# Leaving out repeated scale spreads and zero matmuls in a fused mLSTM-attention and FFN kernel

## What was changed

Both tables are emptied. The 57 repeated spreads and the 24 zero matmuls are not issued; the 16 spreads that signal, every tick, every other instruction and every other wait stay. `keep_busy` is not called any more, and with it goes its wait on a constant.

```diff
 FILL = {
-    (7, 0): 14, (15, 0): 10,
 }
-AGAIN = {1: 4, 2: 4, 3: 1, 7: 4, 8: 6, 9: 3, 10: 10, 11: 8, 12: 11, 13: 6}
+AGAIN = {}
```

## What the kernel has to compute

```python
x = x + mlstm(_layernorm(x), ctx, ctx, igate_w, igate_b, fgate_w, fgate_b, ln_scale)   # 8 heads of 64, causal
x = x + ffn(_layernorm(x), ...)

def ffn(x):                                   # per core: 1024 rows, 512 columns; F = 2048, groups of 128
    h = layernorm(x) * ln_gamma + ln_beta
    w1 = (fc1_q - 128) * scales1[group]       # 512 x 2048
    y = silu(h @ w1 + fc1_bias)
    w2 = (fc2_q - 128) * scales2[group]       # 2048 x 512: 16 groups of 128 rows, 512 scales each
    return x + 0.5 * (y @ w2 + fc2_bias)
```

## The kernel as it stood

| | before |
|---|---|
| median of 3 runs | 277.13 us (276.88 to 277.17) |
| the profiled execution | 277.27 us |
| its span, slowest core | 275.5 us (cores: 273.6 to 275.5) |
| mean granted TensorE clock by core | 0.999 to 1.000 |
| TensorE matmuls busy | 262.2 us, 95% |
| VectorE busy | 201.2 us, 73% |
| repeated spreads (L1084) | 57 matmuls, 40.9 to 65.1 us |
| zero matmuls (L959) | 24, 14 from 111.5 us and 10 from 172.0 us |

### Profiler output for the unedited kernel

How to read it: one execution, slowest core, us unless ns; L and a number is a source line. 1 busy time by engine, 2 the same in 40 slices (tenths; PEclk the granted TensorE clock), 3 DMA queues, 4 the chain that set the end, 5 groups by cost and what they waited for, 6 DMA issues and landing times.

```text
span 275.5 us, 4947 instructions; the slowest of 8 cores (273.6 to 275.5 us)
## 1 busy us (share of the span) xinstructions
PE 262.2 (95%) x1774; PEld 220.4 (80%) x1774; DVE 201.2 (73%) x491; ACT 172.6 (63%) x286; POOL 113.7 (41%) x136
## 2 busy tenths in 40 slices
PE   6899999998999996999999997999999999999995
PEld 5586867887888874789889785888898888888883
DVE  2758799898776899757886859659959767755652
ACT  1533577859978478695758588963675674536340
POOL 6410323732989853453654621604418130231110
PEclk9999999999999999999999999999999999999999
DMA  6999997300000000000170000000210000100002
GB/s 172 248 310 270 312 281 228 117 2 1 0 24 16 2 0 0 4 0 2 38 191 3 1 2 0 0 2 0 79 39 0 0 2 0 71 9 0 4 0 76
DMA packets 15390, 17.27 MB, mean 63 GB/s; under 512 B 884, under 2 KB 11252, under 8 KB 15366
## 3 DMA queue, kind: packets, MB, share of 16 engines
q1 hardware_dynamic: 15078, 16.65, 20.7%
q10 hardware_dynamic: 288, 0.31, 0.4%
HBM read 14.86 MB, written 2.10 MB: 62 GB/s over the span
## 4 chain that ended last, share of the span: by engine, by line
PE 60%; DVE 19%; issue 6%; DVEq 6%; POOL 4%; DMA 2%; ACT 2%; POOLq 0%
PE ZZ L1009 25%; PE YY L982 16%; DVE ybuf L683 5%; PE SA L1183 3%; PE SC L1161 2%; DMA xr<-x 2%; PE SC L1018 2%; PE SC L1135 2%; PE SC L1026 2%; DVE g_r L718 1%; PE YY L953 1%; PE SA L1192 1%; DVE xr L943 1%; DVE w_raw L934 1%; DVEq L710 1%
## 5 line engine op out<-in xcount | busy, mean ns | idle before, releaser
L683 DVE SCALAR_TENSOR_TENSOR ybuf<-YY,ccol,ybuf 128x256 f32<-128x256 f32 x192 | 83.7, 477 | 27.6 <-PE YY L982 24.3
L982 PE MATMUL YY<-hhi,w 128*128 128x256 f32 x256 | 68.9, 291 | 5.2 <-DVE ybuf L683 5.1
L982 PE MATMUL YY<-hlo,w 128*128 128x256 f32 x256 | 65.7, 280 | 0.0
L517 ACT ACTIVATE ybuf<-YY,ccol 128x256 f32<-128x256 f32 x64 | 32.7, 562 | 51.8 <-PE YY L982 51.6
L982 PEld LDWEIGHTS YY<-hhi,w 128*128 128x128 f32 x256 | 48.1, 188 | 13.4 <-DVE ybuf L683 8.4
L418 POOL TENSOR_TENSOR ylo<-yfull,yhi 128x512 fp32r<-128x512 f32 x22 | 28.5, 1298 | 61.5 <-ACT yhi L532 61.5
L1009 PE MATMUL ZZ<-w2h,yhi 128*128 128x512 f32 x128 | 51.4, 402 | 0.2 <-POOL ylo L418 0.2
L982 PEld LDWEIGHTS YY<-hlo,w 128*128 128x128 f32 x256 | 48.1, 188 | 4.1
L1009 PE MATMUL ZZ<-w2h,ylo 128*128 128x512 f32 x128 | 50.6, 395 | 0.0
L1009 PE MATMUL ZZ<-w2l,yhi 128*128 128x512 f32 x128 | 50.1, 392 | 0.0
L1009 PEld LDWEIGHTS ZZ<-w2h,ylo 128*128 128x128 f32 x128 | 24.0, 188 | 5.5
(11 more groups left out here) (143 smaller groups left out, 440.9 us busy)
## 6 DMA issues: line engine op xcount, KB each, us to landing
w_raw<-q SPq DMA_DIRECT2D x16, 512.0 KB, 11.3
kT<-ctxT SPq DMA_DIRECT2D x4, 512.0 KB, 6.4
vaug<-ctx SPq DMA_DIRECT2D x8, 256.0 KB, 5.6
out<-xr SPq DMA_DIRECT2D x8, 256.0 KB, 2.1
xr<-x SPq DMA_DIRECT2D x7, 256.0 KB, 10.7
xr<-x ACTq DMA_DIRECT2D x1, 256.0 KB, 5.9
staged<-gate_wT SPq DMA_DIRECT2D x1, 96.0 KB
ccol<-cols ACTq DMA_DIRECT2D x1, 44.0 KB, 5.9
```

The source lines that it names most:

```text
L517: last = act.activation(ybuf[:, u % 2, js], ypsum[0][:, js], ACT.Identity, bias=b1c[:, j:j + 1], scale=s1c[:, j:j + 1])
L683: last = dve.scalar_tensor_tensor(out=acc, in0=ypsum[k % 2][:, js], scalar=s1c[:, k * NJ + j:k * NJ + j + 1], in1=acc, op0=ALU.mult, op1=A ...
L982: last = pe.matmul(ypsum[k % 2][:, js], w1[:, k, j * P:(j + 1) * P], ht[:, n % 2, k, :], start=ht is hhi, stop=ht is hlo)
```

## Forecast, written ahead of the run

VectorE was taken to set the pace where the repeats stand, TensorE from 70 us on. Less 0.6 us for repeats, plus 0.5 and 2.6 us for the low clock, 277.1 became 279.6 us, range 276.2 to 283.0.

## On the chip

The kernel now needs 2.8% more time.

The changed kernel takes 284.56 us, the median of 4 runs (284.21 to 285.73), against 277.08 us: the ratio is 1.0278, 95% interval 1.0249 to 1.0308. It is slower by 7.5 us. The profiled execution took 284.54 us, with a span of 282.7 us on core 3. Of all executions told of here, one, of the kernel without its nine early repeats, took 294.32 us with the four cores of one die at a granted clock of 0.90; it counts in no ratio.

What follows compares the result with a forecast made beforehand.

Steps and rivals of the forecast that it cites:

- The direction and the first fall: From 52 to 66 us TensorE, working about a third of the time, falls to 1.2 GHz; slower overall, chance 0.63.
- The size of the first fall: Feeding VectorE more slowly costs about 0.5 us; TensorE's recovery from 70 us on costs 2.6 us.
- the bound of 3.1 us: From 70 us on, TensorE's recovery costs at most about half of 6.3 us, 3.1 us; 2.6 us was taken.
- What the repeats themselves cost: Six repeats holding back a spread before 65.54 us, and a little at 51 to 55 us: 0.6 us given back.
- The two later gaps: Near 112 and 172 us: zero matmuls give nothing back; no fall counted, though falls could add up to 3 us each.

## Review

### Why the prediction was wrong

The measured cause: without the fill matmuls TensorE's clock falls to its half level, on the slowest core three times, and the stretches in which TensorE then sets the pace run at half speed. With the repeated spreads alone left out the kernel took 281.52 us, with the zero matmuls alone left out 281.51 us, against 277.00 us, and each time the granted clock was low only in and behind the place that had lost its matmuls. That the low clock costs the time, and not the missing instructions, is shown near 180 us: five cores had the low clock there and three did not; core 3 needed 4.06 us from one matmul to another, core 5 needed 2.51 us, and before the change core 3 needed 2.50 us.

- **The direction and the first fall.** The prediction said that VectorE sets the pace from 51 to 66 us, that the repeats there are mostly free, and that without them the clock falls to 1.2 GHz. All three held: VectorE was busy 6.93 of 8 us from 58 to 66 us after the change too, and the granted clock of core 3 fell to 0.50 after 60 us and came back near 78 us.
- **The size of the first fall.** It was put at 0.5 us while VectorE is fed and 2.6 us behind 70 us. On core 3 the first was 1.49 us (from the scaling of w2 near 65 us to chunk 2's inter matmuls, those with the carried state: 6.20 us against 4.71) and the second 3.12 us (chunk 2's inter to chunk 3's: 15.45 us against 12.33). The first was too small because TensorE sets the pace from 66 us on and not only from 70: it has no gap from 66.28 to 70.95 us, 4.67 us for matmuls that took 3.18 us before, with four fc1 matmuls in 0.85 us instead of 0.47. The second reached the bound of 3.1 us, half of the 6.34 us that 17 matmuls take at the start of the kernel, from which I had taken off without a reason. That this bound fits is partly luck: at the start TensorE was at the slow pace for 4.8 us (2.14 to 6.96 us), here it worked without a gap from 66.28 to 77.9 us before the clock came back.
- **What the repeats themselves cost.** I gave 0.6 us back, above all for a wait of 0.58 us of VectorE before its scaling at 65.54 us, which I laid to the six repeats of piece 13. That was misread: the scaling at 65.54 us is that of piece 12, whose spread had started at 63.24 us, while the spread of piece 13 still ran, to 65.74 us. After the change the wait is still 0.57 us; what it is for is not shown. On core 3 the time from the spread of the layer norm's scale at 31.6 us to this scaling went from 33.39 to 33.19 us: all 57 repeats cost 0.2 us there. Leaving out the nine early ones alone moved the time by nothing that can be measured (ratio 1.0004, 0.9994 to 1.0014).
- **The two later gaps: the step that failed.** The prediction rightly said that the zero matmuls lie beside the path, since VectorE ends last there: with them alone left out, core 4 took 32.41 us across the first gap (from chunk 3's inter to the gate transposes ahead of chunk 4's), as before, and 37.82 us against 37.93 across the second. But it went on that the gaps "are shorter and may pass without a fall", and its sum has nothing for them, though it named a price of up to 3 us each. The clock fell near 117 us on all eight cores and near 180 us on five. On core 3 this took 1.45 us at the first gap and 1.56 us at the second. Leaving out those 24 matmuls costs as much as leaving out the 57. That the gaps are shorter did not save them: at the first one, the idle times of TensorE were 1.28, 0.98 and 0.40 us before and are 1.27, 0.98 and 2.00 us without the 14 zero matmuls; near 180 us no idle time was longer than 1.23 us.

On core 3 the terms sum to -0.20 + 1.49 + 3.12 + 1.45 + 1.56 + 0.60 = 8.0 us, against 7.9 us between the spans. The low clock has 7.6 us of it; the 0.60 us, between 141 and 180 us, is the longer wait of GpSimd for a load, which the prediction did not have.

One effect of the missing repeats lies outside the prediction and outside the clock. With half of the 48 repeats from 49 to 65 us left out, a short VectorE instruction near 66 us took 1.20 us instead of 0.14: a GpSimd instruction now began just ahead of it, and the two ended together. VectorE's next sum came 0.94 us later for it, on core 4 with the clock still at 1.00. That VectorE waits for GpSimd there is read from the common end and was not tested by itself. In the changed kernel the same long instruction is there, but on its slowest core TensorE at half speed covers the delay.

The Trainium skill, page "TensorE: Matmul & The Clock Gate", section "What's actually happening", says that the low clock is the default state, that activity releases it, and it names two states, 1.2 and 2.4 GHz. The traces of the changed kernel agree, with stretches at 1.00 and at 0.50 and mixed values only where a change falls inside a stretch. The same section of the Trainium skill puts the penalty of the ramp, which it tells of the start of a kernel, at under 1% of a typical kernel's span. Here the falls lie inside the kernel, and together they cost more than that: 7.6 of 274.8 us on core 3, 2.8%, because each comes just ahead of a stretch that TensorE bounds.

### What to carry to other kernels

Work that fills an engine's idle time in a stretch that another engine bounds is nearly free there (0.2 us for 57 matmuls here) and can be worth much in the stretch behind it (4.5 us). So ask of each such gap which engine bounds the next stretch, and how much idleness is left when the fill is gone, all gaps of the stretch counted; the idle time in the trace with the fill in place understates it. Even then the answer is no more than a chance: near 180 us the same idle times brought the fall on five cores and not on three. On eight cores the slowest one counts, so a fall that only some cores show can be paid in full. And fill also fixes when other engines meet: after taking it out, look for instructions whose own length has changed.

### What the runs showed of the hardware

- The clock fell though TensorE was never idle for long: on core 3 after the change its matmuls were busy 4.91 of the 8 us from 50 to 58 us, at a clock of 1.00, the longest gap was 1.95 us (to 59.43 us), and the fall came at about 60.8 us.
- Coming back took long: on core 3 TensorE was without a gap worth naming from 66.28 us on, and the clock was at 0.51 on the mean from 72 to 78 us. Behind the two later gaps it was back after some 3.4 us (118.9 to 122.3 us, 180.3 to 183.7 us).
- The same program on eight cores does not fall alike: near 180 us five cores fell and three did not; with the repeats alone left out the fall began near 51 us on cores 4 and 7, near 53 us on cores 2 and 6 and near 60 us on the others.
- With half of the 48 repeats from 49 to 65 us left out the clock held until 66.0 to 68.7 us, and the kernel took 281.49 us, as with none.
- A short VectorE instruction lasted until a GpSimd instruction that began just ahead of it had ended. On all 24 cores of the three kernels without these 48 repeats or with half of them, GpSimd's subtraction near 66 us began 0.09 to 0.10 us ahead of VectorE's multiplication of 32x8 elements, which took 1.20 to 1.22 us and ended within 0.02 us of it. On all 24 cores of the other three, GpSimd began 0.04 to 0.09 us behind it, and it took 0.14 to 0.15 us.
- The page's clock row does not tell of the first microseconds: on core 0 before the change it reads 1.00 from 2 to 9 us, but matmuls of 512 columns start 0.43 us apart up to 6.96 us and 0.23 us apart behind it.
